# Gate spreads as pairs of 64-row products on the two row halves of TensorE, router and logit products as eight 64 by 32 tiles

### Which function is being tuned?

```python
def conv(x, W):                     # 9 taps along a row, a recurrence over the 64 rows
    row_0 = x[:, 0];  row_h = x_h + relu(conv1d_same(row_{h-1}, W))
def ffn0(x):                        # x normalized, as tokens (8, 8192, 64)
    p = softmax(x @ router_w + router_b)            # 8 experts
    top_p, top_i = top_k(p, 2);  top_p /= sum(top_p)
    return sum_k top_p[k] * (x @ expert_w[top_i[k]] + expert_b[top_i[k]])
def ffn1(x):                        # 32 experts choose 8 tokens each, per batch
    probs = softmax(x @ gate_w.T + gate_b, axis=tokens)
    vals, idx = top_k(probs over tokens, 8)
    h = gelu([sum_k vals_k * x[idx_k], 1] @ weight1);  o = [h, 1] @ weight2
    out[idx_k] += vals_k * o
x = x + conv0(ln(x));  x = x + ffn0(ln(x))
x = x + conv1(ln(x));  x = x + ffn1(ln(x))
```

### Which lines change?

The 48 rows of gates stand in both row halves of the 128 (rows 0 to 47 and rows 64 on), and `spread` has its ones accordingly. `gate_spread` contracts 64 rows for each parity p, one on the upper and one on the lower half of the array, into two banks; both wait for the whole of the step before. `scaled` is one instruction of 128x1024 where there were two of 128x512. `route` and `logit` are each eight products of 64 rows by 32 columns, of 256 columns of data, into two banks. The logits then stand by four batches and 128 tokens a pair, where they stood by eight batches and 64 tokens; the tail merges two parts of 8 candidates for each expert, 16, where it merged four, 32. The fills of `pooled_t` go from VectorE to GpSimd. Maxima and positions of the early parts are found for one batch row at a time, of twice the length, in alternate iterations for the first part.

```diff
-Z_BUFS = 6
+Z_BUFS = 3
-CHUNK = PAIRS * J
+CHUNK = PAIRS * W
-NCAND = 4 * K8
+NCAND = 2 * K8
-PART_BATCHES = ({20 + b: (b,) for b in range(B)}, {30 + n: (2 * n, 2 * n + 1) for n in range(B // 2)})
+MAXIMA_AT = ({20 + 2 * b: b for b in range(B4)}, {30 + b: b for b in range(B4)})
+POSITIONS_AT = ({21 + 2 * b: b for b in range(B4)}, {30 + b: b for b in range(B4)})
...
             def gate_spread(k, t, par):
                 for p in range(2):
                     at = p * N_E + 2 * a
                     sel = spread[:, at:at + 2, :].rearrange("r e c -> r (e c)")
-                    step = 2 * G_STEPS * q + 2 * k + p
-                    wait(pe, s_z, step - 1)
-                    mm(g_ps[p], sel, gate_c[n][:, HALF * hb:HALF * hb + HALF], start=True, stop=True
-                       ).then_inc(s_g, 1)
+                    wait(pe, s_z, G_STEPS * q + k)
+                    rows = slice(C * p, C * p + C)
+                    mm(g_ps[p], sel[rows, :], gate_c[n][rows, HALF * hb:HALF * hb + HALF], start=True, stop=True,
+                       tile_position=(C * p, 0)).then_inc(s_g, 1)
...
             def scaled(k, t, par):
-                for p in range(2):
-                    step = 2 * G_STEPS * q + 2 * k + p
-                    dve.wait_ge(s_g, step + 1)
-                    wait(dve, s_ex, step - (Z_BUFS - 1))
-                    nc.vector.tensor_tensor(z_half[(2 * k + p) % Z_BUFS][:, :], g_ps[p], halves(dup_c[n][p], k // EPAIRS),
-                                            ALU.mult).then_inc(s_z, 1)
+                step = G_STEPS * q + k
+                dve.wait_ge(s_g, 2 * (step + 1))
+                wait(dve, s_ex, 2 * (step - (Z_BUFS - 1)))
+                hb, at = k // EPAIRS, 10 + 2 * n
+                nc.vector.tensor_tensor(z_pair[k % Z_BUFS][:, :, :], banks[:, 2:4, :],
+                                        pair_tiles[:, at:at + 2, HALF * hb:HALF * hb + HALF], ALU.mult).then_inc(s_z, 1)
...
             def route(t, par):
                 pe.wait_ge(s_dup_c, 8 * (q + 1))
-                take_turn(0, s_route_c, q + 1)
                 for p in range(2):
-                    for hb in range(2):
-                        at = E2 * (2 * p + hb)
-                        last = mm(turn_ps[0][at:at + E2, :], router_sb[:, :], halves(dup_c[n][p], hb),
-                                  start=True, stop=True, tile_position=(0, at))
-                last.then_inc(s_route_mm, 1)
+                    take_turn(p, s_route_c, q + 1)
+                last = [None, None]
+                for c in range(4):
+                    for p in range(2):
+                        rows = slice(C * p, C * p + C)
+                        last[p] = mm(turn_ps[p][E2 * c:E2 * c + E2, 0:2 * P].rearrange("p (x s) -> p x s", x=2),
+                                     router_sb[rows, :], dup_c[n][p][rows, c::4, :],
+                                     start=True, stop=True, tile_position=(C * p, E2 * c))
+                for p in range(2):
+                    last[p].then_inc(s_route_mm, 1)
...
             def logit(t, par):
-                take_turn(0, s_logit_sb, q + 1)
-                for h in range(2):
-                    mm(turn_ps[0][2 * E2 * h:2 * E2 * h + 2 * E2, :].rearrange("p (b j) -> p b j", b=B),
-                       gate_bd[:, :], hat3_c[:, :, h, :], start=True, stop=True).then_inc(s_logit, 1)
+                for p in range(2):
+                    take_turn(p, s_logit_sb, q + 1)
+                last = [None, None]
+                for c in range(4):
+                    for p in range(2):
+                        rows, hb = slice(C * p, C * p + C), c % 2
+                        last[p] = mm(turn_ps[p][E2 * c:E2 * c + E2, 0:2 * P].rearrange("p (b j) -> p b j", b=B4),
+                                     gate_bd[rows, E2 * p:E2 * p + E2], hat3_c[rows, B4 * hb:B4 * hb + B4, c // 2, :],
+                                     start=True, stop=True, tile_position=(C * p, E2 * c))
+                for p in range(2):
+                    last[p].then_inc(s_logit, 1)
...
             # GpSimd, behind the loop
+            gp.wait_ge(s_logit, 2 * PAIRS)
+            gp.memset(pooled_t[:, :, :], 0.0).then_inc(s_fill, 1)
+            gp.wait_ge(s_fill, 1)
+            gp.memset(pooled_t[C:C + 1, :, :], 1.0).then_inc(s_fill, 1)
...
             # VectorE's tail
-            for b in range(B):
-                done(v.max(out=values[:, b % B4, b // B4, :], in_=logits[:, b, PART_AT[2] - K8:PART_END[2]]))
+            for b in range(B4):
+                done(v.max(out=values[:, b, :], in_=logits[:, b, PART_AT[2] - K8:PART_END[2]]))
...
-            done(v.memset(pooled_t[:, :, :], 0.0))
-            done(v.memset(pooled_t[C:C + 1, :, :], 1.0))
```

More of the change, by code:

```diff
@@ L57 @@
 EARLY_PARTS = len(PART_PAIRS) - 2
-PART_AT = [PART_PAIRS[n] * J + K8 * n for n in range(3)]
-PART_END = [PART_PAIRS[n + 1] * J + K8 * n for n in range(3)]
-PART_BATCHES = ({20 + b: (b,) for b in range(B)}, {30 + n: (2 * n, 2 * n + 1) for n in range(B // 2)})
+PART_AT = [PART_PAIRS[n] * W + K8 * n for n in range(3)]
+PART_END = [PART_PAIRS[n + 1] * W + K8 * n for n in range(3)]
+MAXIMA_AT = ({20 + 2 * b: b for b in range(B4)}, {30 + b: b for b in range(B4)})
+POSITIONS_AT = ({21 + 2 * b: b for b in range(B4)}, {30 + b: b for b in range(B4)})
 ROW = 2 * C
@@ L103, in build @@
         b2_t = sb("b2_t", [C, E2])
-        id_base = sb("id_base", [P, B])
+        id_base = sb("id_base", [P, B4])
         slot_no = sb("slot_no", [P, K8])
@@ L140, in build @@
         gate_c = [sb(f"gate_c{n}", [P, PAIR_COLS], BF16) for n in range(2)]
-        z_half = [sb(f"z_half{n}", [P, HALF]) for n in range(Z_BUFS)]
-        logits = sb("logits", [P, B, CHUNK + EARLY_PARTS * K8])
+        z_pair = [sb(f"z_pair{n}", [P, 2, HALF]) for n in range(Z_BUFS)]
+        z_half = [z_pair[n // 2][:, n % 2, :] for n in range(2 * Z_BUFS)]
+        logits = sb("logits", [P, B4, CHUNK + EARLY_PARTS * K8])
         rl = [sb(f"rl{n}", [P, TOK, N_E]) for n in range(8)]
@@ L147, in build @@
         gate_part = sb("gate_part", [P, B, GATE_BLOCKS, 2 * N_E], BF16)
-        cand = sb("cand", [P, B4, BG, 2 * K8 + 1])
-        cand_pos = sb("cand_pos", [P, B, K8], U32)
+        cand = sb("cand", [P, B4, 2 * K8 + 1])
+        cand_pos = sb("cand_pos", [P, B4, K8], U32)
         cand_a, cand_b = [cand_bits[:, n, :, :] for n in range(2)]
[L153 to L161, removed]
+        cand_late = tail_ids[:, 0, :, :]
+        neg_max = sb("neg_max", [P, B4])
+        early_pos = sb("early_pos", [P, EARLY_PARTS, B4, K8], U32)
+        early_id = sb("early_id", [P, B4, K8])
+        part_base = [id_base] + [sb(f"part_base{n}", [P, B4]) for n in range(1, 3)]
+        early_neg = sb("early_neg", [P, EARLY_PARTS, B4])
+        early_sum = sb("early_sum", [P, EARLY_PARTS, B4])
+        late_sum = sb("late_sum", [P, B4])
+        rescale = sb("rescale", [P, EARLY_PARTS, B4])
         c_val, c_id, c_prob, c_rank = [
-            rl[n][:, TOK // 2 * h:TOK // 2 * (h + 1), :].rearrange("p a e -> p (a e)").rearrange("p (g c) -> p g c", g=BG)
+            rl[n][:, 4 * h:4 * (h + 1), :].rearrange("p a e -> p (a e)").rearrange("p (g c) -> p g c", g=BG)
             for n in range(2) for h in range(2)]
-        part_z = sb("part_z", [P, BG, 4])
+        part_z = sb("part_z", [P, BG, 2])
         top = [sb(f"top{n}", [P, BG]) for n in range(3)]
@@ L170, in build @@
         w2_sb = pair_tiles[:, 8:12, :].rearrange("p a n -> p (a n)").rearrange("p (e a o) -> p e a o", e=E2, a=2)
-        cmp = [tiles.rearrange("p a n -> p (a n)").rearrange("p (g a c) -> p g a c", g=BG, a=NCAND)
-               for tiles in (pair_tiles[:, 12:14, :], pair_tiles[:, 14:16, :], hat_tiles[:, 0:2, :])]
+        cmp = [pair_tiles[:, n, 0:BG * NCAND * NCAND].rearrange("p (g a c) -> p g a c", g=BG, a=NCAND)
+               for n in (12, 13, 14)]
         sel_rows = hat_tiles[:, 2:4, :].rearrange("p a n -> p (a n)").rearrange("p (s c) -> p s c", c=ROW)
@@ L262, in build @@
         s_sel, s_pool = sem("s_sel"), sem("s_pool")
+        s_fill = sem("s_fill")
         s_gathered = [sem(f"s_gathered{g}") for g in range(BG)]
@@ L554, in dup_evac @@
                     return
-                free_again(act, s_z, 2 * G_STEPS, q)
+                free_again(act, s_z, G_STEPS, q)
                 act.wait_ge(s_dup_tr, 2 * q + hb + 1)
@@ L565, in route_evac @@
                     return
-                act.wait_ge(s_route_mm, q + 1)
+                act.wait_ge(s_route_mm, 2 * (q + 1))
                 wait(act, s_ffn_tr, 2 * min(q - (L_X2 - L_ROUTE) + 1, PAIRS) if isinstance(q, int) else
                      2 * (q - (L_X2 - L_ROUTE) + 1))
-                nc.scalar.activation(route_c, turn_ps[0], ACT.Copy).then_inc(s_route_c, 1)
+                nc.scalar.activation(route_c.rearrange("p (f n) -> p f n", f=2), banks[:, 6:8, 0:2 * P], ACT.Copy
+                                     ).then_inc(s_route_c, 1)
             def second_share(t, par):
@@ L593, in logit_evac @@
```

(68 more changed lines are left out.)

37 lines of the change are left out of this document (18 added, 19 removed).

### Where does the old version spend its time?

How to read it: one execution, slowest core, us unless ns; L and a number is a source line. 1 busy time by engine, 2 the same in 40 slices (tenths; PEclk the granted TensorE clock), 3 DMA queues, 4 the chain that set the end, 5 groups by cost and what they waited for, 6 DMA issues and landing times.

```text
span 1472.0 us, 18607 instructions
## 1 busy us (share of the span) xinstructions
PE 1299.4 (88%) x5834; PEld 597.0 (41%) x5834; DVE 1178.3 (80%) x2620; ACT 584.1 (40%) x1118; POOL 686.7 (47%) x673
## 2 busy tenths in 40 slices
PE   2687999999999999999999999999999999885044
PEld 1333344444444444444444444444444444332023
DVE  2467788888888888888889988888888988762984
ACT  1333344444444444444444444444443454422210
POOL 1334454455455555455445545545554454332154
PEclk9899999999999999999999999999999999998557
DMA  1000112222221222222211122222212211114500
GB/s 50 15 18 17 29 43 54 58 58 58 58 58 47 54 58 58 58 58 58 58 46 47 40 56 58 58 58 58 51 50 58 58 44 43 43 45 103 116 24 15
DMA packets 208768, 74.90 MB, mean 51 GB/s; under 512 B 138493, under 2 KB 208189, under 8 KB 208669
## 3 DMA queue, kind: packets, MB, share of 16 engines
q1 hardware_dynamic: 207389, 72.10, 19.8%
q0 software_dynamic: 1024, 1.57, 0.3%
q10 hardware_dynamic: 256, 0.03, 0.0%
HBM read 22.84 MB, written 50.86 MB: 50 GB/s over the span
## 4 chain that ended last, share of the span: by engine, by line
PE 29%; issue 28%; POOL 27%; DVE 12%; ACT 3%; SPq 1%; POOLq 0%; DMA 0%; DVEq 0%; ACTq 0%
PE banks L1142 11%; PE banks L1239 8%; POOL hat_tiles L429 7%; PE banks L1116 4%; POOL hat_tiles L421 4%; POOL hat L421 4%; POOL hat L429 4%; DVE z_half L776 3%; PE banks L1228 3%; POOL gate_part L452 2%; ACT pair_tiles L559 2%; POOL gate_part L458 2%; POOL gate_part L461 1%; POOL ln_mean L413 1%; POOL rl L454 1%
## 5 line engine op out<-in xcount | busy, mean ns | idle before, releaser
L1142 PE MATMUL banks<-pair_tiles,conv_w 128*128 128x512 f32 x1260 | 618.2, 599 | 9.4 <-DVE pair_tiles L763 8.0
L776 DVE TENSOR_TENSOR z_half<-banks,pair_tiles 128x512 f32<-128x512 f32 x512 | 328.1, 683 | 80.4 <-PE banks L1228 80.2
L1142 PEld LDWEIGHTS banks<-pair_tiles,conv_w 128*128 128x128 f32 x1260 | 219.2, 192 | 184.6 <-issue 146.8
L1239 PE MATMUL banks<-z_half,expert_pair_w 128*64 128x512 f32 x1024 | 251.3, 610 | 2.1 <-DVE z_half L776 2.1
L429 POOL TENSOR_TENSOR hat<-hat,ln_rstd 128x1024 f32<-128x1024 f32 x64 | 121.7, 1902 | 213.2 <-DVE ln_rstd L744 213.2
L413 POOL TENSOR_TENSOR ln_mean<-ln_sum,one_over_c 128x16 f32<-128x16 f32 x128 | 28.3, 221 | 341.0 <-DVE ln_sum L723 341.0
L731 DVE TENSOR_REDUCE ln_var<-square 128x16 f32<-128x1024 f32 x128 | 155.2, 1213 | 19.4 <-ACT square L532 19.2
L1228 PE MATMUL banks<-gate_c,spread 128*128 128x512 bf16 x512 | 158.1, 386 | 11.5 <-DVE z_half L776 11.2
L559 ACT ACTIVATE pair_tiles<-banks 64x512 f32<-64x512 f32 x256 | 151.5, 592 | 23.4 <-PE banks L1116 14.8
L429 POOL TENSOR_TENSOR hat_tiles<-hat_tiles,ln_rstd 128x1024 f32<-128x1024 f32 x64 | 121.6, 1901 | 12.1 <-DVE ln_rstd L744 12.1
L537 ACT ACTIVATE ln_dev<-ln_var,eps 128x16 f32<-128x16 f32 x128 | 39.4, 308 | 216.2 <-DVE ln_var L731 215.4
(11 more groups left out here) (186 smaller groups left out, 1516.6 us busy)
## 6 DMA issues: line engine op xcount, KB each, us to landing
pair_tiles<-in_x SPq DMA_DIRECT2D x32, 512.0 KB, 5.1
out_x<-x_t SPq DMA_DIRECT2D x32, 512.0 KB, 3.3
kept_rows<-x_t SPq DMA_DIRECT2D x64, 256.0 KB, 4.8
kept_rows<-hat SPq DMA_DIRECT2D x64, 256.0 KB, 3.5
pair_tiles<-in_L_ffn_weight SPq DMA_DIRECT2D x1, 2080.0 KB
conv_w<-in_L_conv_W SPq DMA_DIRECT2D x4, 80.0 KB, 2.4
bias_rest<-in_L_ffn_expert_b ACTq DMA_DIRECT2D x16, 2.0 KB
conv_w<-in_L_conv_W SPq DMA_DIRECT2D x4, 64.0 KB, 2.5
```

The lines of the kernel that those rows point to most:

```text
L776: nc.vector.tensor_tensor(z_half[(2 * k + p) % Z_BUFS][:, :], g_ps[p], halves(dup_c[n][p], k // EPAIRS), ALU.mult).then_inc(s_z, 1)
L1142: last = mm(conv_ps[l][:, :, lo:hi], conv_w[l][:, tap, :], src[:, :, lo + d:hi + d], start=(i == 0), stop=(i == len(SHIFTS) - 1))
L1239: mm(ffn_ps[hb][C * p:C * p + C, :], expert_pair_w[:, a, :], z_half[(2 * k + p) % Z_BUFS][:, :], start=False, stop=(a == EPAIRS - 1), skip ...
```

### What were the times without the change?

| | us |
|---|---|
| median of 3 runs | 1475.5 |
| the profiled execution's own time | 1473.69 |
| its span in the trace | 1472.0 |
| TensorE matmul busy (5834 instructions) | 1299.4 |
| VectorE busy (2620) | 1178.3 |
| GpSimd busy (673) | 686.7 |
| ScalarE busy (1118) | 584.1 |
| one iteration in the steady loop, from `y_turn(0)` at 736.08 to the next at 775.43 | 39.35 |
| busy in 700.00 to 739.30: TensorE, VectorE, ScalarE, GpSimd | 39.12, 34.79, 17.57, 20.16 |
| the tail, from the last logits at 1362.35 to the span's end | 109.65 |

### What happened to the run time?

Faster: a run takes 1.2% less time than it did.

The changed kernel takes 1457.55 us (median of 4 runs, 1456.0 to 1459.03) where the kernel before took 1475.18 us in the same comparisons: a ratio of 0.9878, 95% interval 0.9861 to 0.9895. It is 17.6 us faster; 1430 us was forecast, with a range of 1402 to 1456 us. The measured time lies above that range.

The account below looks back on a forecast made before the run. The prediction took the loop's period as a ring through all engines, TensorE pacing only gate steps 2 to 4, and the tail as nearly all VectorE's chain. 1475.5 - 29 (loop) - 16 (tail) = 1430.5; predicted 1430 us, range 1402 to 1456.

Parts of the forecast that it names:

- the tail's total: After the last logits: smaller comparisons, sums, picks and ids, fewer maxima, no fills on VectorE, less the gathers; 16 us saved.
- the loop's 29 us: In the loop: spreads 2 to 4 give 0.64 us, multiplications 0.25; 0.9 us an iteration over 32 iterations.
- the cost of a pair of spreads: TensorE's two streams of 512 bfloat16 columns: about 0.43 us between issues, should take 0.21 side by side.
- The ring: The loop's 39.35 us period as a chain through all engines; TensorE sets the pace only over gate steps 2 to 4.
- Router and logit products: On TensorE in the loop: near 0.85 us each, giving back 0.43 each, not counted as time saved.
- The multiplications: In the loop: two of 683 ns overlapping to 1.28 become one of 1.22; some four on the ring give 0.25.
- The gathers: In the tail: issued one after another, they keep perhaps 1 us of the saving back.
- The slower case that the prediction named: In the loop: spreads and single multiplication wait in turn, 1 us an iteration, halves not overlapping: 1491 us; chance of slower 0.04.

### Why was the prediction wrong?

**The direction was right and the tail's total close, the loop's 29 us were not there.** The change made the kernel 17.6 us faster (1475.18 to 1457.55), and the cause is the tail: from the last logits to the end it takes 94.63 us instead of 109.65, 15.0 us less, against 16 forecast. There each expert's best 8 tokens are now merged from 16 candidates instead of 32, so that VectorE's full comparisons take 0.43 us each instead of 1.24, and GpSimd does two fills in its stead. With the loop's products, multiplications and waits put back as they were, and the new tail kept, the kernel took 1456.36 us, no more than with all of the change. Up to the last logits the change gained 1.5 us, where 29 were forecast: some 20 from cheaper spreads and 8 from one wide multiplication instead of two.

**The step that failed is the cost of a pair of spreads.** A pair of spreads is the two bfloat16 products that spread the gates for one step. The prediction took them as 0.43 us that would become 0.21 with each on one row half of TensorE, and counted that at steps 2 to 4, 0.64 us an iteration. The halves do overlap: with every pair issued twice, the second pair added 0.22 us. But one pair between whole-array products takes 0.32, and the whole-array blocks ahead of it and behind it grow by about 0.1 us each: the convolution block that has such a pair on both sides went from 1.68 to 1.88 us. From step 1's spreads to the products that turn the tokens, four pairs gave 0.46 us and the convolutions between them took back 0.40. In the trace the weight load for step 3's spread, which started 0.42 us ahead of its product before, now starts with it, and so does the load of the whole-array product behind. That is how the gain was lost: the array changes its shape twice for each pair, and at each change no weight load runs beneath the product ahead. With the spreads alone put back on all 128 rows, the block between two pairs was back at 1.67 us, and the kernel took 1457.01 us, the same time. The Trainium skill says in "TensorEngine Tiling (Array Packing)", section "Key Properties", that changing the tiling mode, not just the tile, drains TensorE. This trace agrees, at some 0.1 us a change. The kernel before shows the same where its whole-array spreads stand ahead of the router's products on 32 columns: that pair took 0.54 us from start to start instead of 0.43.

**The ring was drawn with the right engines, and too little of TensorE on it.** The prediction counted steps 2 to 4 as the stretch where TensorE sets the pace. With every pair issued twice, the period grew by 0.98 us, some 4.5 times 0.22: the part of the iteration with steps 0 to 4 grew by 0.91, the part with steps 5 to 7 by 0.06. So TensorE paces steps 0 to 4. Leaving out all spreads but step 0's, and with them the waits of the multiplications for them, took 1.17 us off the period before the maxima set in and 32 us off the kernel. So the place can pay; the change saved next to nothing there. This error would have made the forecast gain larger, not smaller, and did not cause the miss.

**Router and logit products: right that they give nothing in the steady loop.** The prediction priced them at 0.85 us each, which was low. They fell from 0.99 and 0.96 us to 0.59 and 0.60, from start to start. From the products that turn the tokens to TensorE's first product behind the carry of the second convolution, the undisturbed iteration took 17.47 us before and 17.45 after, as ScalarE's eight copies (4.91 us) and VectorE's choice of experts set that stretch. With these products on all rows again, the steady periods did not move (937.68 us for 24, in both kernels with whole-row spreads).

**The multiplications: right in size, nothing came through.** One of 128x1024 takes 1218 ns and the next operation follows 1.13 to 1.14 us behind its start, where two of 128x512 took 1.20. The prediction priced four of them at 0.25 us an iteration; the measured period fell by 0.07 for everything together. The prediction left out that the single multiplication starts only when both spreads are done. With whole-row spreads it started 0.65 us behind the first of them, where the first of two had started 0.42 us behind it, and the carry behind it came 0.16 us later; half-row spreads only took that back. In the first three periods, where the pipeline fills, the change lost 2.9 us (107.24 to 110.11). Two kernels with the new tail and all products on 128 rows, one with the wide multiplication and its waits and one with the two of before, took 110.88 and 106.54 us there, and 1461.22 and 1456.36 in all. The granted clock from 75 to 90 us was 0.80 of full speed before, 0.67 in the changed kernel and 0.89 with the old multiplications: in the changed kernel TensorE was busy for 11.19 of these 15 us instead of 12.91, and got the lower level, 1.2 instead of 2.4 GHz, for longer. Whether the wait or the clock came first was not taken apart.

**The tail: the total came close, partly by luck.** The experts are taken in two groups. From the last logits to the end of the first group's choice it was 30.42 us and is 20.35, for comparisons of 0.43 instead of 1.24 us, no fills of 0.92 on VectorE, and shorter maxima, positions and ids. From there to the pooled tokens it was 27.04 and is 24.29. The rest went from 52.19 to 49.99 us. Together 15.0. By these figures VectorE's own work fell by about 15.8 us (10.07 and 2.75, the 5.47 us of waiting added, the 2.49 us of the slow operation below taken off), against some 17 forecast. The gathers, though, were priced at perhaps 1 us and kept back 5.5: the 16 of them take 20.1 us in both kernels and start 0.9 us behind the first group's choice in both, so that VectorE, which had not waited for them, now stands 5.47 us for the last. Two things that the forecast did not have made up for it. VectorE's first weighting of the gathered tokens took 3.17 us before, with GpSimd at work on its own products, and takes 0.68 now, ahead of them; why was not taken apart. And 128 small products of the second layer took 3.64 us at a granted clock of 0.50 and now take 1.99 at 1.00.

**The slower case that the prediction named** did not come. In it the spreads and the one multiplication wait for each other in turn, at 1 us an iteration. But the multiplications end ahead of the next spreads at every step on the ring (step 2's at 431.04, step 3's spreads start at 431.56), and the halves do overlap.

### What carries over to other kernels?

Price a product on part of the rows by the time from the start of the product ahead of it to the start of the product behind it, not by its own length: here running two halves side by side saved 0.21 us and the two changes of shape cost about as much. By these prices it pays where several such products stand in a row, as a second pair in the same shape cost only 0.22 us; one pair between whole-array products gained nothing. Price a wider operation by what it waits for, too, and not only by its length. When a change for the loop also alters the layout of its results, put the loop back alone: here the side effects, a merge of 16 candidates instead of 32 above all, were the whole gain.

### What did the runs show that was not expected?

- The weight load of a whole-array product started up to 0.42 us ahead of that product when the one ahead was whole-array too, and a load across a change to or from 64 rows did not start ahead at all (428.15 for 428.57 before; 431.55 for 431.56 and 431.88 for 431.88 after).
- TensorE is busy for 38.76 of 39.30 us in the changed kernel's steady loop, yet it paces only part of the iteration: with every pair of spreads issued twice, the 21.53 us with steps 0 to 4 grew by 0.91 us, and the other 17.45 us, with three doubled pairs in them, by 0.06.
- Two kernels that differ only in one multiplication of 1024 columns or two of 512, with their waits, had a granted clock of 0.66 and 0.89 of full speed from 75 to 90 us, and their first three periods took 110.88 and 106.54 us.
